# Quantised attention: four score banks in one pass, 16-bit transposes of the probabilities, applied values computed channel-major

### What is the reference?

```python
B, D, H = 32, 256, 16            # x: (32, 128, 256); heads of 16 channels
DH = D // H; SCALE = DH ** (-0.5)
def _fq(x, delta, zp, n_bits):
    xi = _round_ste(x / delta) + zp
    xq = jnp.clip(xi, 0.0, 2.0 ** n_bits - 1.0)
    return (xq - zp) * delta
def _attn(x, ctx, wq, wk, wv, wo, bo, dq, dk, dv, dw):
    q = (x @ wq).reshape(b, n, H, DH).transpose(0, 2, 1, 3)
    k = (ctx @ wk).reshape(b, m, H, DH).transpose(0, 2, 1, 3)
    v = (ctx @ wv).reshape(b, m, H, DH).transpose(0, 2, 1, 3)
    sim = jnp.einsum('bhid,bhjd->bhij', _fq(q, dq, 128.0, 8), _fq(k, dk, 128.0, 8)) * SCALE
    attn = jax.nn.softmax(sim, axis=-1)
    out = jnp.einsum('bhij,bhjd->bhid', _fq(attn, dw, 0.0, 8), _fq(v, dv, 128.0, 8))
    return out.transpose(0, 2, 1, 3).reshape(b, n, D) @ wo + bo
h1 = _ln(x, ln1_g, ln1_b)
x = _attn(h1, h1, a1_wq, ...) + x          # self attention
h2 = _ln(x, ln2_g, ln2_b)
x = _attn(h2, context, a2_wq, ...) + x     # cross attention
...                                        # feed-forward, rotary attention
```

### What was edited?

The four groups of scores get four banks and are computed together; maxima and subtractions take two banks (eight heads) at a time. The probabilities are written as 16-bit floats whose bits are the level, transposed in 16 bits, eight heads into one bank, and that bank is read as 16-bit integers. The values lie in pairs of heads, padded with zeros, as the stationary operand; their product with the levels comes out with channels on the partitions, so that the transpose and the second copy of the output go. Queries and values are turned to 16 bits by two copies in place of one. The orders of the steps on VectorE, ScalarE and TensorE change. The operation that normalises x stays the one it was. Four tiles for the values and a 16-bit identity are set up once. Unchanged helpers are those of the listing above.

```diff
I8 = mybir.dt.int8
...
 F16 = mybir.dt.float16
...
         cT = [sb(f"cT{i}", [P, KD, P]) for i in range(2)]
-        NV = 1
-        QV = dict(q=slice(0, D), v=slice(D, D + NV * D))
-        whole = [sb(f"whole{i}", [P, (1 + NV) * D], I8) for i in range(2)]
-        ints = [sb(f"ints{i}", [P, (1 + NV) * D], F16) for i in range(4)]
+        PAIR = 2 * DH
+        whole_q = [sb(f"whole_q{i}", [P, D], I8) for i in range(2)]
+        whole_v = [sb(f"whole_v{i}", [P, D], I8) for i in range(2)]
+        q16 = [sb(f"q16_{i}", [P, D], F16) for i in range(2)]
+        v16 = [sb(f"v16_{i}", [P, 2 * PAIR * (H // 2)], F16) for i in range(4)]
         kw = [sb(f"kw{i}", [P, KD, 2, P], F16) for i in range(2)]
...
         e = [sb(f"e{i}", [P, H, P]) for i in range(4)]
-        y = [sb(f"y{i}", [P, H, P]) for i in range(2)]
+        y = [sb(f"y{i}", [P, H, P], F16) for i in range(2)]
+        ident16 = sb("ident16", [P, P], F16)
         pT = [sb(f"pT{i}", [P, H, P], F16) for i in range(2)]
...
         rows = [sb(f"rows{i}", [P, 3, H]) for i in range(2)]
-        o = [sb(f"o{i}", [P, D]) for i in range(2)]
         oT = [sb(f"oT{i}", [P, KD, P]) for i in range(2)]
...
-        bank_s = [sh.bank[3], sh.bank[4]]
-        bank_t = [sh.bank[5], sh.bank[6]]
+        bank_ln, bank_qk, bank_vo = sh.bank[0], sh.bank[1], sh.bank[2]
+        bank_s = sh.bank[3:7]
+        pair_s = [sh.banks[:, (3 + 2 * n) * BANK:(5 + 2 * n) * BANK].rearrange("q (h k) -> q h k", k=P) for n in range(2)]
+        bank_t = sh.bank[7].bitcast(F16)
+        bank_level = sh.bank[7].bitcast(I16)
...
         v_whole = sem("v_whole")
...
         scores_done = sem("scores_done")
...
         av_done = sem("av_done")
...
         oT_ready = sem("oT_ready")
...
                 dve.tensor_scalar(sc[:, 4:5], sc[:, 4:5], 1.0 / LEVEL, None, ALU.mult).then_inc(steps_ready, 1)
...
+                dve.tensor_scalar(sc[:, 5:6], sc[:, 5:6], 0.0, LEVEL, ALU.max, ALU.mult).then_inc(steps_ready, 1)
                 for m, x, part in ((6, 1, "even"), (7, 1, "odd")):
...
                 dve.memset(x[:, :, :, :], 0.0).then_inc(levels_set, 1)
+            for x in v16:
+                dve.memset(x[:, :], 0.0).then_inc(levels_set, 1)
             dve.memset(ones[:, :], 1.0).then_inc(levels_set, 1)
+            dve.tensor_copy(ident16[:, :], ident).then_inc(levels_set, 1)
...
             def step(t, r):
                 def normalised():
...
-                def row_max(g):
+                def row_max(n):
                     b, p = t - 1, (r - 1) % 2
...
-                        dve.wait_ge(scores_done, 4 * b + g + 1)
-                        dve.tensor_reduce(mx[p][:, 4 * g:4 * g + 4],
-                                          bank_s[g % 2][:, :].rearrange("q (h k) -> q h k", h=4),
-                                          AX.X, ALU.max).then_inc(max_ready, 1)
-                def subtract(g):
+                        dve.wait_ge(scores_done, b + 1)
+                        dve.tensor_reduce(mx[p][:, 8 * n:8 * n + 8], pair_s[n], AX.X, ALU.max).then_inc(max_ready, 1)
+                def subtract(n):
                     b, p = t - 1, (r - 1) % 2
...
-                        dve.wait_ge(max_ready, 4 * b + g + 1)
-                        if g == 0:
+                        dve.wait_ge(max_ready, 2 * b + n + 1)
+                        if n == 0:
                             wait_from(dve, y_ready, 2 * (b - 3))
-                        dve.tensor_tensor(e[(r - 1) % 4][:, 4 * g:4 * g + 4, :],
-                                          bank_s[g % 2][:, :].rearrange("q (h k) -> q h k", h=4),
-                                          mx[p][:, 4 * g:4 * g + 4, None].to_broadcast([P, 4, P]),
+                        dve.tensor_tensor(e[(r - 1) % 4][:, 8 * n:8 * n + 8, :], pair_s[n],
+                                          mx[p][:, 8 * n:8 * n + 8, None].to_broadcast([P, 8, P]),
                                           ALU.subtract).then_inc(sub_ready, 1)
...
                 def statistics():
...
                 row_max(0)
+                row_max(1)
                 normalised()
-                row_max(1)
+                denominators(0)
+                denominators(1)
+                denominators(2)
                 subtract(0)
                 subtract(1)
-                denominators(0)
-                row_max(2)
-                denominators(1)
-                denominators(2)
-                subtract(2)
-                row_max(3)
-                subtract(3)
...
                         pool.wait_ge(row_ready, 3 * b + 3)
-                        wait_from(pool, yT_done, 4 * (b - 1))
+                        wait_from(pool, yT_done, 2 * (b - 1))
                         hs = slice(8 * n, 8 * n + 8)
...
         def _(act):
             act.wait_ge(steps_ready, STEPS * len(layers))
...
             def step(t, r):
...
-                def whole_q():
+                def whole_queries():
                     b, p = t, r % 2
...
                         act.wait_ge(qk_done, b + 1)
-                        wait_from(act, ints_ready, b - 1)
-                        act.activation(whole[p][:, QV["q"]], bank_qk[:, 0:D], ACT.Copy,
+                        wait_from(act, q_ready, b - 1)
+                        act.activation(whole_q[p][:, :], bank_qk[:, 0:D], ACT.Copy,
                                        scale=scs[layer_of(r, 0)][:, 0:1]).then_inc(q_whole, 1)
...
                 def key_bytes():
...
                         act.wait_ge(qk_done, b + 1)
-                        wait_from(act, scores_done, 4 * (b - 1))
+                        wait_from(act, scores_done, b - 1)
                         for n in range(2):
...
-                def whole_v():
+                def whole_values():
                     b, p = t, r % 2
...
                         act.wait_ge(v_done, b + 1)
-                        v = whole[p][:, QV["v"]]
-                        for n in range(NV):
-                            act.activation(v[:, n * D:(n + 1) * D], bank_v[:, 0:D], ACT.Copy,
-                                           scale=scs[layer_of(r, 0)][:, 2:3]).then_inc(v_whole, 1)
-                def floated_ints():
+                        wait_from(act, v_ready, b - 1)
+                        act.activation(whole_v[p][:, :], bank_vo[:, 0:D], ACT.Copy,
+                                       scale=scs[layer_of(r, 0)][:, 2:3]).then_inc(v_whole, 1)
+                def queries():
+                    b, p = t, r % 2
+                    if live(b, N):
+                        act.wait_ge(q_whole, b + 1)
+                        wait_from(act, scores_done, b - 1)
+                        act.activation(q16[p][:, :], whole_q[p][:, :], ACT.Copy).then_inc(q_ready, 1)
+                def values():
                     b = t
...
-                        act.wait_ge(q_whole, b + 1)
-                        act.wait_ge(v_whole, NV * (b + 1))
+                        act.wait_ge(v_whole, b + 1)
                         wait_from(act, av_done, b - 3)
-                        act.activation(ints[r % 4][:, :], whole[r % 2][:, :], ACT.Copy).then_inc(ints_ready, 1)
+                        act.activation(v16[r % 4][:, :].rearrange("k (n c d) -> k n c d", c=4, d=DH)[:, :, ::3, :],
+                                       whole_v[r % 2][:, :].rearrange("k (n c d) -> k n c d", c=2, d=DH),
+                                       ACT.Copy).then_inc(v_ready, 1)
...
                 def scaled_output():
...
                         act.wait_ge(av_done, b + 1)
-                        wait_from(act, oT_done, b - 1)
-                        act.activation(o[p][:, :], bank_o[:, 0:D], ACT.Copy, scale=scs[layer_of(r, -4)][:, 4:5]).then_inc(o_ready, 1)
-                def levels(g):
+                        wait_from(act, proj_done, b - 1)
+                        act.activation(oT[p][:, :, :].rearrange("c k t -> c (k t)"), bank_vo[:, D:2 * D], ACT.Copy,
+                                       scale=scs[layer_of(r, -4)][:, 4:5]).then_inc(oT_ready, 1)
+                def levels(n):
                     b, p = t - 3, (r - 3) % 2
...
-                        act.wait_ge(yT_done, 4 * b + g + 1)
-                        if g == 0:
+                        act.wait_ge(yT_done, 2 * b + n + 1)
+                        if n == 0:
                             wait_from(act, av_done, b - 1)
-                        act.activation(level[p][:, g * BANK:(g + 1) * BANK, 0], bank_t[g % 2][:, :],
+                        act.activation(level[p][:, n * 8 * P:(n + 1) * 8 * P, 0], bank_level,
                                        ACT.Copy).then_inc(pT_ready, 1)
...
                 def exponentials(n):
...
-                        act.wait_ge(sub_ready, 4 * b + 2 * n + 2)
+                        act.wait_ge(sub_ready, 2 * b + n + 1)
                         es = e[(r - 1) % 4][:, 8 * n:8 * n + 8, :].rearrange("q h k -> q (h k)")
```

(119 more changed lines are left out.)

### What does the profiler show before the change?

How to read it: one execution, slowest core, us unless ns; L and a number is a source line. 1 busy time by engine, 2 the same in 40 slices (tenths; PEclk the granted TensorE clock), 3 DMA queues, 4 the chain that set the end, 5 groups by cost and what they waited for, 6 DMA issues and landing times. The chain is left out here.

```text
span 1486.9 us, 37965 instructions
## 1 busy us (share of the span) xinstructions
PE 1412.6 (95%) x13248; PEld 1232.6 (83%) x13248; DVE 1160.2 (78%) x2158; ACT 851.8 (57%) x1673; POOL 972.4 (65%) x1000
## 2 busy tenths in 40 slices
PE   4999999999999987999999959999999999999985
PEld 3777777777777767999999958999999999999974
DVE  5899999999999966444444358989898989889873
ACT  3899999999999975444334333333444344343332
POOL 5888888888888873444444325666666666666653
PEclk9999999999999998999999979999999999999997
DMA  9100000000000000000000000000000000000000
GB/s 341 53 1 0 0 0 0 18 17 19 14 18 14 18 2 1 1 1 0 0 0 0 2 19 11 9 17 17 16 15 16 21 16 15 15 15 20 9 9 15
DMA packets 28734, 28.74 MB, mean 19 GB/s; under 512 B 6768, under 2 KB 27248, under 8 KB 28400
## 3 DMA queue, kind: packets, MB, share of 16 engines
q1 hardware_dynamic: 28656, 27.69, 5.9%
HBM read 23.49 MB, written 4.19 MB: 19 GB/s over the span
## 5 line engine op out<-in xcount | busy, mean ns | idle before, releaser
L348 POOL TENSOR_TENSOR att_y<-att_e,att_rows 128x1024 f32<-128x1024 f32 x128 | 242.8, 1897 | 13.8 <-DVE att_rows L264 7.1
L1264 ACT ACTIVATE rot_pT<-bank 128x512 f32<-128x512 f32 x128 | 76.5, 598 | 252.6 <-PE bank L1383 252.6
L337 POOL TENSOR_TENSOR att_half<-att_e 128x512 f32<-128x512 f32 x128 | 162.8, 1272 | 65.0 <-ACT att_e L463 64.8
L271 DVE TENSOR_REDUCE att_mx<-bank 128x4 f32<-128x512 f32 x256 | 173.5, 678 | 31.4 <-PE bank L575 30.2
L1195 POOL TENSOR_TENSOR rot_e<-rot_e,rot_rows 128x512 f32<-128x512 f32 x128 | 133.0, 1059 | 93.5 <-DVE rot_rows L1072 93.5
L281 DVE TENSOR_TENSOR att_e<-bank,att_mx 128x512 f32<-128x512 f32 x256 | 169.8, 684 | 2.3
L455 ACT ACTIVATE att_pT<-bank 128x512 uint8<-128x512 f32 x256 | 147.5, 610 | 38.9 <-PE bank L586 38.9
L586 PE MATMUL bank<-cst,att_y 128*128 128x128 f32 x1024 | 151.9, 282 | 2.4 <-POOL att_y L348 2.0
L100 PE MATMUL bank<-ff_h_high,ff_w_high 128*128 128x256 f32 x512 | 146.8, 287 | 6.3 <-DVE ff_h_low L747 6.3
L463 ACT ACTIVATE att_e<-att_e,att_sc 128x1024 f32<-128x1024 f32 x128 | 149.8, 1170 | 2.5 <-DVE att_e L281 2.5
L782 POOL TENSOR_TENSOR ff_g_low<-ff_gated,ff_g_high 128x256 fp32r<-128x256 f32 x128 | 93.4, 739 | 81.4 <-ACT ff_g_high L825 81.4
(11 more groups left out here) (151 smaller groups left out, 4424.9 us busy)
## 6 DMA issues: line engine op xcount, KB each, us to landing
att_cT<-in_ctxT SPq DMA_DIRECT2D x32, 128.0 KB, 2.0
rot_cT<-in_ctxT SPq DMA_DIRECT2D x32, 128.0 KB, 2.0
out<-rot_fin SPq DMA_DIRECT2D x32, 128.0 KB, 1.7
xs<-in_x SPq DMA_DIRECT2D x1, 3200.0 KB, 15.7
ff_w<-in_ff_w SPq DMA_DIRECT2D x1, 2048.0 KB, 11.7
ff_w<-in_ff_w SPq DMA_DIRECT2D x1, 1024.0 KB, 14.1
Wq<-in_Wq SPq DMA_DIRECT2D x1, 1024.0 KB, 15.5
Wk<-in_Wk SPq DMA_DIRECT2D x1, 1024.0 KB, 11.7
```

The costliest lines, as they stand in the source:

```text
L271: dve.tensor_reduce(mx[p][:, 4 * g:4 * g + 4], bank_s[g % 2][:, :].rearrange("q (h k) -> q h k", h=4), AX.X, ALU.max).then_inc(max_ready, 1)
L337: pool.tensor_tensor(half[:, hs, :], e[(r - 2) % 4][:, hs, 0:P // 2], e[(r - 2) % 4][:, hs, P // 2:P], ALU.add).then_inc(half_ready, 1)
L348: pool.tensor_tensor(y[p][:, hs, :], e[(r - 3) % 4][:, hs, :], rows[p][:, 2, hs, None].to_broadcast([P, 8, P]), ALU.mult).then_inc(y_ready, 1)
```

### What were the times without the change?

| What | Value |
|---|---|
| Time, median of 3 (lowest to highest) | 1489.48 us (1487.96 to 1489.64) |
| Profiled execution: its time / its span | 1488.73 us / 1486.9 us |
| Busy over the span: TensorE, VectorE, ScalarE, GpSimd | 95%, 78%, 57%, 65% |
| Quantised stages: last scaling of probabilities starts at | 551.5 us |
| Statistics (line 294) of two items on end start at | 299.87 us, 308.05 us |
| ScalarE's wait for transposed probabilities, 100 to 540 us | 27.2 us, 54 times |
| VectorE's wait for scores, 100 to 540 us | 15.7 us, 43 times |

### What happened to the run time?

The edit cost 3.9% of the run time.

The changed kernel takes 1546.45 us, median of four runs (1545.12 to 1547.86), against 1488.72 us for the kernel before: ratio 1.0388, 95% interval 1.0370 to 1.0406. It is 57.7 us slower; 1458 us had been forecast. Its profiled execution has a span of 1543.3 us, 56.4 us more than before.

What follows compares the result with a forecast made beforehand. VectorE and ScalarE, with waits from their fixed orders, were taken to bound the quantised stages; 8.18 to about 7.7 us an item, 0.48 us over 64 items, takes 31 us off 1489.5: about 1458 us, range 1438 to 1478.

Steps and rivals of the forecast that it cites:

- VectorE's sum: Quantised stages: wider maxima and subtractions save 0.35 to 0.45 us an item, from 7.65 to about 7.25 us busy.
- statistics and residual: VectorE work of about 0.9 us an item in the quantised stages, expected to cover waiting for score matmuls.
- the new loop of waits from the maxima to the next item's scores: Next scores wait for both subtractions, first maximum for eight score matmuls (0.4 to 1.1 us); 0.2 to 0.5 us waiting stays.
- the other stages keep their time: Outside the quantised stages no change in time was forecast; the whole 31 us saving comes from the quantised stages.
- the costs of the merged work: Quantised stages: wide reduction 1209 ns, level copies about 1.05 us, 16-bit copies about 0.43, eight score matmuls 0.4 to 1.1.
- the strongest risk: TensorE and ScalarE alternate on one turned-probabilities bank, 0.4 us a half: about 8.3 us an item, 1497 us; slower overall 0.06.

### Why was the prediction wrong?

It forecast 1458 us, from 8.18 down to 7.7 us an item in the quantised stages. The kernel took 1546.45 us, against 1488.72 before.

- **The main cause: VectorE's normalisation of x waits for GpSimd, and TensorE and the next item wait for it.** The operation takes 0.40 us alone; in the changed kernel its median is 0.99 us and its longest 1.84, since it ends only when the GpSimd instruction that was running when it began has ended: so it was for 52 of the 64 items, each 0.15 us behind. Before, it stood between two short maxima of 0.68 us and began in most items when only some 0.25 us of a GpSimd instruction were left, so that it took 0.406 us in the median. The change put it behind two maxima of 1.2 us each, where it meets a GpSimd instruction of 1.90 us; it comes late and is then held. In TensorE's order the application of the levels stands behind the transposes of this x, behind that the projections, the residual, and then the maxima of the next item. TensorE waited 102 us for this x in the changed kernel; before, only once, at the start, for 11.2 us. With its input in PSUM, and nothing else changed, the kernel took 1484.09 us, 62.4 us less; with each scaling of GpSimd cut into two instructions 1506.90; with the operation moved between the two wide maxima, where it is still held up but no engine waits for it, 1484.38. By the Trainium skill, SBUF — State Buffer, section "SBUF: two separate sides", VectorE in a two-port mode and GpSimd take one pair of ports under an exclusive lock for a whole instruction; the traces agree, with 0.87 us behind a piece of 1.04 us and 1.73 us behind an instruction of 1.90 us. By the Trainium skill, VectorE: DVE Perf Modes, section "Mode 2×_2P — use both read ports for one tensor", that mode needs its operands in SBUF; the 0.536 us from PSUM, which never stretch (0.533 to 0.540 us, 57 times), agree.
- **The step that failed** is VectorE's sum, with the wait behind it. About 7.25 us of busy time an item were forecast, with the normalisation at what it cost before; VectorE was busy for about 7.84 us (87.05 of 100 us, at 9.01 us an item), and the normalisation took 1.12 us in the mean, not 0.42. The prediction then counted on "0.9 us of statistics and residual" to cover the new loop of waits from the maxima to the next item's scores, with 0.2 to 0.5 us of waiting left; TensorE's wait for the late x was put at nothing, and it measured 102 us in all. How long the operation takes depends on when it starts. The move behind the maxima was in the diff and was not priced, nor was TensorE's order behind it.
- **Not foreseen: the clock.** With TensorE idle for this x, its granted clock fell from 1.00 to 0.88 (200 to 300 us), with stretches at 0.50 in which the value projection took 2.04 us and not 1.10. It was a consequence more than a cause: filling the idle time with extra matmuls brought the clock back to 0.97 to 1.00 but only 7.5 us, as the normalisation's median rose to 1.66 us; with its input in PSUM, so that nothing holds it up, the same matmuls gave 11.4 us.
- **Not foreseen: 12 us in a stage that was not touched.** The prediction said that the other stages keep their time. From the first normalisation of the feed-forward stage to the end the changed kernel needs 937.3 us, not 925.4, and 11 of the 12 us lie behind the last normalisation there. In the rotary stage, which comes last, TensorE stops four times with "issue" as the cause, 8.6 us in all, and 58 packets of instructions are loaded and not 23. Four of these packets lie close around each stop, but that they cause it was not tried.
- **Right: the costs of the merged work.** Wide maxima at 1.205 us, subtractions at 1.218, level copies at 1.036 (1.05 estimated), 16-bit copies at 0.42 and 0.44 (0.43), eight score matmuls in 0.40 us. With the input in PSUM and the extra matmuls together, thus without hold-up and low clock, the period is 7.70 us, the forecast 7.7, and the kernel takes 1472.70 us. VectorE is then busy for 7.44 us of the 7.70 (96.6%), against 7.25 forecast, of which 0.13 us is the dearer input from PSUM, and idle for 0.26, within the 0.2 to 0.5 forecast. The 12 us of the later stages are most of what is then missing to 1458.
- **Wrong: what was named as the strongest risk.** With one bank for the turned probabilities, two engines were to take turns at 0.4 us of waiting a half, for 8.3 us an item and 1497 us; two such halves on top of the forecast 7.7 would make 8.5 us and some 1510 us, so its 8.3 was low by its own terms. TensorE's idle time before these transposes is 7.5 us in the whole kernel. The outcome lay on the slower side, but by another way.

### What carries over to other kernels?

An operation like this normalisation (one tensor from SBUF, scaled by two columns, back to SBUF) is priced by what GpSimd runs when it starts: in an order that is changed, look for where it will fall, keep it early, so that no engine waits for it, and keep the GpSimd instructions beside it short. Not every VectorE operation from SBUF to SBUF is held up: the row sums over 128x1024 took 1.20 to 1.22 us in all 64 items, beside GpSimd or not. An edit of one line (the normalisation between the two maxima) turned 3.9% slower into 0.4% faster than before. When extra work that removes a low clock brings little, look for a second wait that the regained time may run into.

### What did the runs show of the hardware that was not expected?

- Waiting counts as busy. VectorE's duration holds the time for which it is held up: this shows as 0.7 us of "work" an item in the mean (1.12 us against 0.42), up to 1.4 us, and in no list of waits; the waits show on the engines behind it, on TensorE first. The hint is a fixed operation with a wide spread, 402/990/1837 ns.
- The order of items locks into a pattern. In the changed kernel, from about 100 to 290 us, the normalisation took about 1.66, 0.65, 0.40 us and again in turn, with 9.5 to 10.0 us for two items and 7.7 to 7.8 for the third; in the second layer it takes 0.6 to 1.8 us without so plain a turn. With the extra matmuls it took 1.73 us in each of six items on end, at 8.71 us an item (298 to 342 us).
- The rotary stage lost time with its code unchanged. Wait list of TensorE, 945 to 1500 us, of the changed kernel (us in total, times, longest):

```profile
PE banks L101 <- issue: 8.6, 4, 2.3
```

The transfers of the same stretch, and then those of the kernel before, 900 to 1440 us:

```profile
q8 instruction: 58, 0.95, 0.7%
```

```profile
q8 instruction: 23, 0.38, 0.3%
```

The kernel before has no such stop in its list. The stage's loop runs five rounds of four items, so it goes back to its start four times, and the stops come 76 us, about four items, apart (1114, 1191, 1267 and 1342 us). Around the first of them four packets of 16 KB are loaded within 10 us, from 1111 to 1121 us, where otherwise there is about one in 10 us. The kernel before loads none at all from 1060 to 1357 us. So its loop seems to find its code in place and the changed kernel's does not; this is read from the traces and was not tried. All six experiments kept the high count, 85 or 86 of these packets in the whole kernel against 50, and the four stops (8.9 to 9.5 us), so they don't tell whether the place of the code is the cause.
